# Depool product as three fp32r products, with one context buffer

## What was changed

The scaled context is copied by ScalarE into `ctx_hi` (fp32r), and GpSimd makes `ctx_lo` from the difference; the 128x128 weight is likewise split into `dep_hi` and `dep_lo`. TensorE does three fp32r products. The space comes from the context, which has one buffer in place of two (its next load waits for `ctx_lo`), and from `depool`, which moves into `e1m`; the sum with x goes into `xs` in place of `e1m`. ScalarE's copy of the attention base stands ahead of its rounding of the depool weight. The two banks that take the routed state products are exchanged. The wait for `l_read` stands later on TensorE. At the start W_in, Wq and Wv are staged in other buffers, Wo is loaded before Wq and Wk, and Wv is loaded once Wo's split has freed its rows.

```diff
-        ctx = sb("ctx", [P, 2, DG])
+        ctx = sb("ctx", [P, DG])
+        ctx_hi, ctx_lo = (sb(n, [P, D], F32R) for n in ("ctx_hi", "ctx_lo"))
...
-        depool = sb("depool", [P, D])
+        dep_hi, dep_lo = (sb(n, [P, P], F32R) for n in ("dep_hi", "dep_lo"))
...
-        resid = e1m
+        depool = e1m
...
-        w_stage = [[depool, q2, q1, k1], [x1, e1p, e1m, e2p], [o, e2m, q1_t[:, :, :].rearrange("p a t -> p (a t)"), k2_exp]]
...
+        w_in_t = [o, e2m, q1_t[:, :, :].rearrange("p a t -> p (a t)"), k2_exp]
...
+        w_stage = [[ctx[:, 0:D], q2, q1, k1], [x1, e1p, e1m, e2p], wo_rows]
...
+        def twice(eng, semaphore, tile, part):
+
+            if not isinstance(tile, int) or tile >= 0:
+                eng.wait_ge(semaphore, 2 * tile + part)
...
             def load_x(t, par):
 
-                at(sp, s["resid_made"], t - 2)
+                at(sp, s["x1_made"], t - 2)
                 sp.dma_start(xs[:, par, :], x_rows[bass.ds(t * P, P), :]).then_inc(x_in[par], 16)
 
             def load_ctx(t, par):
-                at(sp, s["dep_made"], t - 2)
-                at(sp, s["ctx_sq"], t - 2)
+                twice(sp, s["lo_split"], t - 1, 1)
                 row = sp.value_load(first_row[0:1, bass.ds(t, 1)], min_val=0, max_val=B * PLEN - P)
-                sp.dma_start(ctx[:, par, :], ctx_rows[bass.ds(row, P), :]).then_inc(ctx_loaded[par], 16)
+                sp.dma_start(ctx[:, :], ctx_rows[bass.ds(row, P), :]).then_inc(ctx_loaded[par], 16)
 
             load_x(0, 0)
...
+            sp.wait_ge(s["wo_split"], KC)
+            sp.wait_ge(s["w_in_in"], 16 * KC)
+            load_w(w_stage[2], wv, s["w_in_in"])
...
-            g.memset(state[:, :, :, :], 0.0)
-            g.memset(depool_last[:, :], 0.0).then_inc(s["zeroed"], 1)
...
+            pool.wait_ge(s["weights_split"], 3 * KC)
+            g.memset(state[:, :, :, :], 0.0)
+            g.memset(depool_last[:, :], 0.0).then_inc(s["zeroed"], 1)
...
-                    g.tensor_tensor(ctx[:, pa, 0:D], ctx[:, pa, 0:D], g_init_s[:, :], ALU.mult).then_inc(s["ctx_scaled"], 1)
+                    g.tensor_tensor(ctx[:, 0:D], ctx[:, 0:D], g_init_s[:, :], ALU.mult).then_inc(s["ctx_scaled"], 1)
+                    twice(pool, s["hi_rounded"], a, 1)
+                    at(pool, s["dep_made"], a - 1)
+                    g.tensor_tensor(ctx_lo[:, :], ctx[:, 0:D], ctx_hi[:, :].bitcast(F32), ALU.subtract).then_inc(s["lo_split"], 1)
...
+                    twice(pool, s["hi_rounded"], a, 2)
+                    g.tensor_tensor(dep_lo[:, :], w_depool[:, :], dep_hi[:, :].bitcast(F32), ALU.subtract).then_inc(s["lo_split"], 1)
...
                     at(pool, s["dep_copied"], a)
-                    at(pool, s["kt1_made"], a - 1)
-                    dense_rows(pool, a - 1)
-                    at(pool, s["x1_made"], a - 1)
-                    at(pool, s["xb_made"], a)
-                    g.tensor_tensor(resid[:, :], depool[:, :], xs[:, pa, :], ALU.add).then_inc(s["resid_made"], 1)
+                    twice(pool, s["ctx_scaled"], a, 1)
+                    g.tensor_tensor(xs[:, pa, :], depool[:, :], xs[:, pa, :], ALU.add).then_inc(s["resid_made"], 1)
...
+                    twice(act, s["ctx_scaled"], a, 2)
+                    at(act, s["dep_made"], a - 1)
+                    sc.copy(ctx_hi[:, :], ctx[:, 0:D]).then_inc(s["hi_rounded"], 1)
+                if live(b):
...
-                    at(act, s["facq_made"], b)
+                    twice(act, s["fac_made"], b, 2)
...
                     sc.activation(decay_w[:, :], dist_p[:, :], ACT.Exp, scale=LN_A).then_inc(s["decay_made"], 1)
...
                     sc.copy(o_base_t[:, :], bank[4][:, :]).then_inc(s["o_base_t_made"], 1)
+                if live(a):
+                    at(act, s["dep_w_made"], a)
+                    at(act, s["dep_made"], a - 1)
+                    sc.copy(dep_hi[:, :], w_depool[:, :]).then_inc(s["hi_rounded"], 1)
...
+                    act.wait_ge(s["dep_moved"], 16 * b + 16)
...
                     at(pe, s["low_out"], b)
-                    at(pe, s["l_read"], b)
...
                     at(pe, s["low_copied"], b)
+                    at(pe, s["l_read"], b)
                     gates().then_inc(s["z_made"], 1)
...
-                    at(pe, s["dep_w_made"], a)
-                    at(pe, s["ctx_scaled"], a)
+                    twice(pe, s["hi_rounded"], a, 1)
+                    twice(pe, s["hi_rounded"], a, 2)
+                    twice(pe, s["lo_split"], a, 1)
+                    twice(pe, s["lo_split"], a, 2)
                     at(pe, s["dep_copied"], a - 1)
-                    mm(bank[4][:, :], w_depool[:, :], ctx[:, pa, 0:D], start=True, stop=True).then_inc(s["dep_made"], 1)
-                if live(c):
-
-                    for bk, prs, made in ((6, (0, 1), s["kv0_made"]), (5, (2, 3), s["kv1_made"])):
+                    mm(bank[4][:, :], dep_hi[:, :], ctx_hi[:, :], start=True, stop=False)
+                    mm(bank[4][:, :], dep_hi[:, :], ctx_lo[:, :], start=False, stop=False)
+                    mm(bank[4][:, :], dep_lo[:, :], ctx_hi[:, :], start=False, stop=True).then_inc(s["dep_made"], 1)
+                if live(c):
+
+                    for bk, prs, made in ((5, (0, 1), s["kv0_made"]), (6, (2, 3), s["kv1_made"])):
...
-                    at(pe, s["kv1_added"], b - 1)
+                    at(pe, s["kv0_added"], b - 1)
                     turn(5, e2p).then_inc(s["q2_turned"], 1)
...
-                    at(pe, s["kv0_added"], b - 1)
+                    at(pe, s["kv1_added"], b - 1)
                     attention(k2_t, q2_t, True).then_inc(s["a2_made"], 1)
...
                     at(dve, s["dep_made"], a)
+                    at(dve, s["kt1_made"], b)
+                    dense_rows(dve, b)
...
-                    ve.tensor_tensor(kept, kept, bank[6][:, :].rearrange("p (a e d) -> p a e d", a=2, e=NE),
+                    ve.tensor_tensor(kept, kept, bank[5][:, :].rearrange("p (a e d) -> p a e d", a=2, e=NE),
...
-                    ve.tensor_tensor(kept, kept, bank[5][:, :].rearrange("p (a e d) -> p a e d", a=2, e=NE),
+                    ve.tensor_tensor(kept, kept, bank[6][:, :].rearrange("p (a e d) -> p a e d", a=2, e=NE),
...
-                    ve.scalar_tensor_tensor(x1[:, :], bank[7][:, :], rs_a[:, 0:1], resid[:, :], ALU.mult,
+                    ve.scalar_tensor_tensor(x1[:, :], bank[7][:, :], rs_a[:, 0:1], xs[:, pa, :], ALU.mult,
```

More of the change, by code:

```diff
@@ L210, in xattn_ffn @@
         hi_no = scratch[1][:, 3, 0:NCOL]
-        w_stage = [[depool, q2, q1, k1], [x1, e1p, e1m, e2p], [o, e2m, q1_t[:, :, :].rearrange("p a t -> p (a t)"), k2_exp]]
+        w_in_t = [o, e2m, q1_t[:, :, :].rearrange("p a t -> p (a t)"), k2_exp]
         wo_rows = [xs[:, 1, :], depool_last[:, :], *(state[:, :, :, :].rearrange("p a s d -> p (a s d)")[:, j * D:(j + 1) * D] for j in range(2))]
+        w_stage = [[ctx[:, 0:D], q2, q1, k1], [x1, e1p, e1m, e2p], wo_rows]
         w_low = kt1[:, :, :].rearrange("p a n -> p (a n)").rearrange("p (c n) -> p c n", c=KC)
-        w_in_rows = ctx[:, :, :].rearrange("p a n -> p (a n)").rearrange("p (c n) -> p c n", c=KC)
-        w_in_t = w_in_rows
         lo_no = scratch[2][:, 0, 0:NCOL]
@@ L235, in xattn_ffn @@
             ctx_sq ctx_var tri_made cum_made dist_made dist_pos decay_made carry_made past_made dep_w_made
-            dep_made dep_copied dep_moved xb_made ctx_scaled resid_made w_made x1_made x1_steps x1_var x1_rs
+            dep_made dep_copied dep_moved ctx_scaled hi_rounded lo_split resid_made w_made x1_made x1_steps x1_var x1_rs
             xn_turned xn_hi_made xn_lo_made x1_moved
-            low_made low_out low_turned low_copied l_steps l_read l_sub_made rank_made hot_rs_made l_exp_made fac_made facq_made
+            low_made low_out low_turned low_copied l_steps l_read l_sub_made rank_made hot_rs_made l_exp_made fac_made
             q1_made k1_made v_made q1_copied k1_copied v_copied
@@ L309, in _, with load_w @@
             sp.dma_start(lens_i[B * LCF:NCOL, 0:TAIL], lens[:, LCF * P:PLEN]).then_inc(s["lens_in"], 16)
-            sp.dma_start(w_in_rows, w_in.rearrange("(c p) n -> p c n", p=P)).then_inc(s["w_in_in"], 16)
-            for stage, src in zip(w_stage, (wq, wk, wv)):
+            for k in range(KC):
+                sp.dma_start(w_in_t[k][:, :], w_in[k * P:(k + 1) * P, :]).then_inc(s["w_in_in"], 16)
+            def load_w(stage, src, landed):
                 for k in range(KC):
-                    sp.dma_start(stage[k][:, :], src[k * P:(k + 1) * P, :]).then_inc(s["weights_in"], 16)
+                    sp.dma_start(stage[k][:, :], src[k * P:(k + 1) * P, :]).then_inc(landed, 16)
             wo_by_head = wo.rearrange("(a m j d) n -> m j d a n", a=2, m=2, j=2)
@@ L318, in _ @@
                         sp.dma_start(wo_rows[2 * j + a][m * DK:(m + 1) * DK], wo_by_head[m, j][:, a, :]).then_inc(s["wo_in"], 16)
+            load_w(w_stage[0], wq, s["weights_in"])
```

(59 more changed lines are left out.)

## What the kernel has to compute

```python
h = rmsnorm(layernorm(x), g_res) @ W_in.T + b_in
h_patch = rmsnorm(ctx, g_init)[..., :512]
a, u = exp(-dt), dt * bcoef * (h_patch / dt)      # dt a constant
s = scan(s * a + u, axis=1)                       # over 1601 context rows
plug = clip(cumsum(boundary_mask, axis=1) - 1, 0, plen - 1)
x = x + s[plug] + h
# then: x + ffn(layernorm(x)), q/k/v/gates/experts, chunks of 64
```

## The kernel as it stood

| | before |
|---|---|
| median of 3 runs | 2269.05 us (2265.47 to 2271.85) |
| the profiled execution, its own time | 2271.72 us |
| its span | 2270.0 us |
| TensorE (PE) busy | 2197.9 us (97%) |
| VectorE (DVE) busy | 1988.9 us (88%) |
| ScalarE (ACT) busy | 1364.6 us (60%) |
| GpSimd (POOL) busy | 1089.4 us (48%) |
| depool product, L897, all tiles | 66.5 us in 128 records |
| chain that ended last | PE 95%, DVE 3% |

### Its profile

The page is one execution under the profiler, slowest core; times in us unless marked ns, Lnnn a source line. Parts: engine busy times, 40 slices in busy tenths (PEclk is TensorE's granted clock), DMA queues, the critical chain, the costliest instruction groups (busy, mean ns, idle before and its releaser), DMA issues.

```text
span 2270.0 us, 49193 instructions
## 1 busy us (share of the span) xinstructions
PE 2197.9 (97%) x15855; PEld 1662.0 (73%) x15855; DVE 1988.9 (88%) x4440; ACT 1364.6 (60%) x2719; POOL 1089.4 (48%) x888
## 2 busy tenths in 40 slices
PE   5499999999999999999999999999999999999997
PEld 3377777777777777777777777777777777777775
DVE  5788988988988988898898898898898889889885
ACT  1466666665665665665666666666565566566653
POOL 4544544545444544544554454544554454455442
PEclk9699999999999999999999999999999999999998
DMA  4233233233233223323323323323322332332330
GB/s 127 42 43 36 37 46 44 27 45 46 26 44 46 27 43 46 28 42 46 33 37 46 40 31 45 46 25 44 46 26 43 46 27 42 46 29 41 46 19 10
DMA packets 51186, 91.52 MB, mean 40 GB/s; under 512 B 15252, under 2 KB 15348, under 8 KB 51160
## 3 DMA queue, kind: packets, MB, share of 16 engines
q1 hardware_dynamic: 46112, 89.60, 31.5%
q10 hardware_dynamic: 5048, 1.59, 0.3%
HBM read 57.22 MB, written 16.78 MB: 33 GB/s over the span
## 4 chain that ended last, share of the span: by engine, by line
PE 95%; DVE 3%; issue 0%; ACTq 0%; POOL 0%; ACT 0%; DMA 0%; POOLq 0%; DVEq 0%
PE pair_r L752 11%; PE pair_r L754 10%; PE pair_r L753 10%; PE pair_a L767 6%; PE pair_a L904 5%; PE pair_o L746 4%; PE pair_o L962 3%; PE pair_r L790 3%; PE pair_r L746 3%; PE pair_o L775 3%; PE pair_o L782 3%; PE pair_o L963 3%; PE pair_o L966 3%; PE pair_a L798 3%; PE pair_o L805 2%; PE pair_o L897 2%
## 5 line engine op out<-in xcount | busy, mean ns | idle before, releaser
L467 POOL TENSOR_TENSOR gate_lo<-gate_l,gate_hi 128x512 fp32r<-128x512 f32 x128 | 163.9, 1303 | 301.7 <-ACT gate_hi L615 301.7
L453 POOL TENSOR_TENSOR rs_a<-var_a,minus_half 128x2 f32<-128x2 f32 x64 | 45.0, 704 | 385.1 <-DVE var_a L1129 385.1
L573 ACT CAST xhat_hi<-pair_o 128x512 fp32r<-128x512 f32 x64 | 37.4, 585 | 234.4 <-PE pair_o L746 234.4
L657 ACT ACTIVATE v_e<-pair_r,onehot_rs 128x512 f32<-128x512 f32 x256 | 155.0, 689 | 14.5 <-PE pair_a L904 13.3
L499 POOL TENSOR_TENSOR state<-state,dec_first 128x1280 f32<-128x1280 f32 x64 | 149.4, 2335 | 14.0 <-DVE dec_first L1314 9.8
L475 POOL TENSOR_TENSOR kt<-k,e1m 128x512 f32<-128x512 f32 x64 | 83.8, 1310 | 136.2 <-ACT e1m L635 136.2
L597 ACT ACTIVATE gate_l<-gate_l 128x1024 f32<-128x1024 f32 x64 | 67.9, 1061 | 110.2 <-DVE gate_l L1163 110.2
L485 POOL TENSOR_TENSOR o_rs<-o_var,minus_half 128x8 f32<-128x8 f32 x64 | 128.7, 2010 | 6.9
L483 POOL TENSOR_TENSOR o<-o,g_silu 128x512 f32<-128x512 f32 x64 | 81.9, 1279 | 100.8 <-ACT q L649 100.8
L904 PE MATMUL pair_a<-v_e,kt 128*64 128x256 f32 x1024 | 125.4, 387 | 3.5 <-DVE o L1231 3.5
L904 PEld LDWEIGHTS pair_a<-v_e,kt 128*64 128x64 f32 x1024 | 68.0, 137 | 79.0 <-issue 47.6
(11 more groups left out here) (382 smaller groups left out, 7766.4 us busy)
## 6 DMA issues: line engine op xcount, KB each, us to landing
ctx<-in_ctx SPq DMA_DIRECT2D x64, 512.0 KB, 3.6
xs<-in_x SPq DMA_DIRECT2D x64, 256.0 KB, 3.7
depool_last<-depool SPq DMA_DIRECT2D x64, 256.0 KB, 11.2
out<-x_late SPq DMA_DIRECT2D x64, 256.0 KB, 2.2
k<-e1m SPq DMA_DIRECT2D x128, 2.0 KB, 1.7
ctx<-in_L_xattn_W_in SPq DMA_DIRECT2D x1, 1024.0 KB, 6.3
k<-gate_l SPq DMA_DIRECT2D x64, 2.0 KB, 1.7
q<-in_L_ffn_Wq SPq DMA_DIRECT2D x2, 256.0 KB, 7.6
```

Of the source, the lines that this page charges most:

```text
L467: g.tensor_tensor(gate_lo[:, z, :], gate_l[:, z, :], gate_hi[:, z, :].bitcast(F32), ALU.subtract).then_inc(s[lo], 1)
L657: last = sc.mul(v_e[:, e, :], bank[3][:, :], onehot_rs[:, e:e + 1])
```

## Forecast, written ahead of the run

TensorE was taken to bound the loop (busy 97% of the span, 95% of the chain of waits). The sum was 2269 - 16.6 + 9 + 1, about 2262 us, with a range from 2250 to 2280 us.

## Timing with the edit

Run time stayed within half a per cent, up by 0.44%.

The changed kernel took 2278.15 us (median of 5 runs, 2275.62 to 2280.79) against 2267.7 us (5 runs) of the kernel before: ratio 1.0044, 95% interval 1.0033 to 1.0055. It is slower by 10.45 us. The prediction had 2262 us, a gain. The measured time is next to the 2278 us given there for "the whole 0.4 us reaches TensorE", but what made it is only in small part that.

What follows compares the result with a forecast made beforehand.

Steps and rivals of the forecast that it cites:

- the whole 0.4 us reaches TensorE: Case against a gain: VectorE's full delay reaches TensorE in every tile, 25 us against 16.6, giving 2278 us.
- Three fp32r products save 0.26 us per tile, 16.6 us, all on the path: TensorE's depool product: three fp32r products take 0.69 us against 0.95 us for one fp32, over 64 tiles.
- VectorE's small operations meet GpSimd's subtraction and lose up to 0.4 us, which costs 0.1 to 0.2 us a tile: VectorE, before TensorE's V product: small SBUF operations slowed by GpSimd's context subtraction, 6 to 12 us back in all.
- the named one: VectorE's small SBUF operation at 1108.30, expected to fall within GpSimd's subtraction at about 1107.4 to 1108.7.
- The single context buffer is harmless: Context load: with one buffer it costs nothing, being reloaded some 20 us before it is read.
- Exchanging the state banks removes a possible wait: Banks of the routed state products: exchanging them removes a possible wait; no size was given.
- The first tile pays about 1 us: First tile: the new steps cost about 1 us, once.
- The strongest way to the other side: Case for a slower kernel: VectorE's whole 0.4 us delay reaches TensorE every tile, 25 us against 16.6, 2278 us.

## Review

### Why the prediction was wrong, and where it was right

The change made the kernel slower (2278.15 us against 2267.7 us, ratio 1.0044), where 2262 us was forecast. The main cause: ahead of the depool product, the four waits for the split operands stand behind TensorE's wait for VectorE's attention sums, and they need register arithmetic. The sums are the last thing to arrive, so TensorE's queue works off two register instructions and two waits, 0.1 us apart, while its array runs out of work, and the product's weights are loaded only after them, 0.41 us behind the sums and not 0.05 us as before. (Before, three plain waits stood in the same place of the source, without such arithmetic, and cost nothing: the queue had them done 2.2 us ahead of the sums.) With those waits alone (and the one for the old depool copy, which stands with them) put ahead of the wait for the sums, the kernel took 2263.99 us, 14.2 us less, which is more than the whole loss. The second cause is smaller: GpSimd's new subtraction for the low part of the context holds up VectorE; with it alone moved behind the gate subtractions the kernel took 2272.96 us, 5.2 us less. With both moved it took 2259.31 us, 8.4 us less than before the change.

Point by point:

- "Three fp32r products save 0.26 us per tile, 16.6 us, all on the path": this step failed, and it turned the sign. In the changed kernel the stretch from the start of the last V product (the product just ahead) to the next group grew from 1.18 us to 1.24 us (medians). The term was wrong twice over. First, it set 0.95 us, which includes the step into the next group, against three bare pitches of 0.23 us; but the step from the last fp32r product into that group takes 0.33 us. The products are worth 1.18 - 1.02 = 0.16 us a tile, 10 us in all and not 16.6 us, when they start on time, measured in the kernel with the waits moved, and again as 0.16 us when the fp32 product was put back into the kernel with both parts moved. Second, 0.15 us of late start and 0.08 us of uncovered weight load a tile, 14.2 us in all, were put at nothing: the diff showed more waits and a helper that multiplies, and I counted only data and engines. With what the runs showed the sum is -10 + 14.2 + 5.2 = 9.4 us; 10.45 us was measured.
- "VectorE's small operations meet GpSimd's subtraction and lose up to 0.4 us, which costs 0.1 to 0.2 us a tile": the mechanism was right, the price a little high. The operation that was hit was the one before the named one, a 128x8 operation with two SBUF inputs, 0.54 us in place of 0.22 us (median of 64). V started 0.05 us later in odd and 0.15 us later in even tiles, 0.10 us on average; with the subtraction moved it starts within 0.02 us of where it did before the change, and that was worth 5.2 us, 0.08 us a tile, where the forecast had 6 to 12 us. From that operation on VectorE was said to have no gap; it had one of 0.15 us, a wait for ScalarE ahead of its gate product. The Trainium skill says in "SBUF — State Buffer", section "Who interferes with whom", that a VectorE instruction with two SBUF inputs contends with a GpSimd instruction that reads SBUF, over a pair of ports that is an exclusive lock. The trace agrees: the operation began 0.77 us after GpSimd's and ended within 0.03 us of it.
- "The single context buffer is harmless": right. The kernel that has it, with both parts moved, beats the kernel before by 0.39% (interval 0.25% to 0.53%).
- "Exchanging the state banks removes a possible wait": no gain or loss of it is seen. After the depool stretch TensorE's steps are the same as before to 0.01 us; it wasn't tried alone.
- "The first tile pays about 1 us": it paid 2.0 us (17.04 us to the second tile against 15.08 us), but the start-up ahead of it was 4.9 us shorter (first tile at 75.3 us against 80.3 us), a gain that the sum didn't have. All five traces of kernels with the change start the first tile at 75.2 to 75.7 us, so it comes with the change; which part of it makes it none of the runs took apart.
- The strongest way to the other side was given as 2278 us, by the full 0.4 us reaching TensorE in every tile. The time matched by luck, the mechanism didn't: only some 0.1 us did, the products gained less than was set against it, and the rest was the queue.

What made the forecast likely to fail was not the hardware but the accounting. For the GpSimd part I asked who stands last at each wait. For the depool product I did not, though VectorE's sums end 0.04 to 0.06 us before the last V product starts, that is, just when the queue has to go on to the next weight load.

### What to carry to other kernels

Put the wait that resolves last at the end of a group of waits, and every wait that is long since true, above all one whose value must be worked out in registers, ahead of it: here that order alone was worth 14.2 us of 2278 us, with no other instruction changed. The source's order doesn't tell: the kernel before had the late wait first too, with three plain waits behind it, and its queue still had it last, on the weight load. Look at the queue's own records behind the operation that is waited for. When one product is replaced by several, count from the last product ahead to the first one behind on both sides, and look at whether the first weight load is still covered. In-order queues of transfers carry a wait on to all that stands behind it, so a buffer's reload that is harmless by itself may still delay small urgent rows.

### What the runs showed of the hardware that I had not expected

- The chain of waits put 17% of the span on VectorE and 6% on issue in the changed kernel, 16% and 6% with the queue's loss gone, and 3% and 0% with only GpSimd's subtraction moved: it marked the cause worth 5 us and not the one worth 14 us.
- A register instruction or a wait that TensorE's queue has to work off alone, behind a wait just resolved, costs about 0.1 us each (0.095, 0.09, 0.105 us from start to start, medians of 60 tiles), though their own records last 0.03 to 0.05 us. In tile 3, one of the few outside the hardware loop, no register instruction stood there, and the weight load came 0.18 us after the sums and not 0.41 us.
- Late weights seem to cost apart from late starts: behind a first product whose weight load wasn't covered the next one came after 0.31 us in place of 0.23 us, and after 0.30 us in tile 3, where the first product was on time.
- With one SyncE transfer made to wait for the depool product a tile took 2 us more (33.61 to 35.74 us in even tiles), most of it in VectorE's waits for transfers queued behind it.
